# One set of statistics for two norms, edge sums in five places a block, one-hots one place ahead

## The diff under test

The first pass computes the statistics of a chunk once: the second norm's divisor is worked out from the variance of the first, as sqrt((1 + eps) var + eps squared), and both normalised tiles are written from the raw rows. The two bias rows of the second pass are each split in three bf16 parts, and added by one bf16 product with three rows of ones, where a float32 product with one row was used. The first steps of the sort that belonged to the second pass move to its start. In the third pass the chunks are of 2, then eleven times 4, then 3 tiles. Each block's edges are summed in five places, one group of four tiles in each (the last place takes what is left over), alternating between two banks of PSUM; VectorE makes a whole group's one-hots with two broadcast operations, one place before TensorE uses them, in two buffers. The gather's indices are stored to DRAM, and loaded again group by group; the row numbers are kept as bytes.

```diff
--- before.py
+++ after.py
@@ -34,14 +34,17 @@
...
-GROUP_SHIFT = GROUP.bit_length() - 1
-MAX_GROUPS = (P * EC + FILLERS * P * TILES) // GROUP + 2 * BLOCKS + 1
-MAX_ROUNDS = -(-GT * MAX_GROUPS // RING)
+IN_RING = 4
+RING = IN_RING * GT
...
+        def c_ahead(eng, first, step, last):
+
+            first()
+            step(0, 0, LEAD, CT)
+            with eng.Fori(0, C_LOOPED) as it:
+                for q in (0, 1):
+                    step(it * 2 + (1 + q), 1 - q, CT, CT)
+            step(CHUNKS - 2, (CHUNKS - 2) % 2, CT, TAIL_C)
+            last(CHUNKS - 1, (CHUNKS - 1) % 2, TAIL_C)
+
+        def block_no(i, k):
+
+            return k if isinstance(i, int) and i == 0 else i * CT + (LEAD - CT + k)
+
+        def c_rows(a, i, nt):
+
+            return a[bass.ds(block_no(i, 0) * P, nt * P), :].rearrange("(t p) d -> p t d", p=P)
+
+        idx_parts = ((x1[0], 0, HEAD_T), (x1[1], HEAD_T, MID_T), (cx, MID_T, TT))
+        assert max(z - a for _, a, z in idx_parts) <= CT * D
+
+        def block_starts(eng, n0, n):
+
+            return [eng.value_load(group_i[0:1, bass.ds(n0 + q, 1)], min_val=0, max_val=MAX_GROUPS) for q in range(n)]
+
+        def groups_of(eng, starts, j, s_, group):
+
+            if s_ < SLOTS - 1:
+                group(starts[j] + s_, 0)
+            else:
+                with eng.Fori(starts[j] + s_, starts[j + 1]) as q:
+                    group(q, 1)
+
+        def places(nt_next):
+
+            blocks = CT if nt_next == CT else nt_next - 1
+            return [(e_, w_, j, s_) for e_ in range(EXP) for w_ in range(3) for j in range(blocks) for s_ in range(SLOTS)
+                    if j * PER_STEP + s_ == e_ * 3 + w_]
 
         block = ctx.enter_context(nc.Block())
 
@@ -361,18 +405,15 @@
             rounds = pool.value_load(rounds_i[0:1, 0:1], min_val=2, max_val=MAX_ROUNDS)
...
             def gather_round(r, first):
-                for j in range(RING):
-                    half = j // HALF
-                    if j % HALF == 0:
-                        pool.wait_ge(idx_staged[half], (r + 1) * 16)
-                    if j % SUB == 0:
-                        if not first:
-                            pool.wait_ge(tiles_used, r * RING + j + SUB - RING + GT)
-                        pool.sem_inc(pool_go, 1)
-                    pool.indirect_dma_start(
-                        ring[:, j, :], None, xn_rows,
-                        bass.IndirectOffsetOnAxis(ap=gather_idx[:, half, j % HALF:j % HALF + 1], axis=0),
-                    ).then_inc(gathered[j // SUB], 16)
+                for g in range(IN_RING):
+                    pool.wait_ge(idx_staged[g], (r + 1) * 16)
+                    if not first:
+                        pool.wait_ge(groups_used, r * IN_RING + (g + 1 - IN_RING + 2))
+                    pool.sem_inc(pool_go, 1)
+                    for t in range(GT):
+                        pool.indirect_dma_start(
+                            ring[:, g * GT + t, :], None, xn_rows,
+                            bass.IndirectOffsetOnAxis(ap=gather_idx[:, g, t:t + 1], axis=0)).then_inc(gathered[g], 16)
 
             gather_round(0, True)
...
-            def norm(i, b, k):
-                act.wait_ge(ax_stats, 2 * i + k + 1)
-                nc.scalar.activation(sd[:, :], mv[:, :, 1], ACT.Sqrt, bias=eps_ln[:, 0:1]).then_inc(ax_sd, 1)
+            def norm(i):
+
+                act.wait_ge(ax_stats, i + 1)
+                nc.scalar.activation(sds[:, 0, :], mv[:, :, 1], ACT.Sqrt, bias=eps_ln[:, 0:1])
+                nc.scalar.activation(sds[:, 1, :], mv[:, :, 1], ACT.Sqrt, scale=1.0 + LN_EPS,
+                                     bias=eps_twice[:, 0:1]).then_inc(ax_sd, 1)
...
                     for f in range(KF):
                         mm(tile(0, j), qT[:, f, j * P:(j + 1) * P], kvw[:, f, :], start=f == 0, stop=False)
-                    ins = mm(tile(0, j), ones[0:1, :], bo_row[0:1, :], start=False, stop=True)
+                    ins = mm(tile(0, j), bias_ones[:, :], bias_rows[:, 0, :], start=False, stop=True)
...
-            pe.sem_inc(tiles_used, GT)
-
-            def block_sum(i, k, half):
-
-                a, z = half_block(pe, i, k, half)
-                if half == 0:
-                    pe.wait_ge(block_read, i * CT + k + 1)
-                    mm(ps[:, 6, 0:D], zero_row[0:1, 0:P], zero_row[0:1, 0:D], start=True, stop=False)
-                with pe.Fori(a, z) as q:
+            pe.sem_inc(groups_used, 2)
+
+            def block_sum(n, starts, j, s_, buf):
+
+                sums = ps[:, 6 + buf[0], 0:D]
+                if s_ == 0:
+                    if not (isinstance(n, int) and n < 2):
+                        pe.wait_ge(block_read, n)
+                    mm(sums, zero_row[0:1, 0:P], zero_row[0:1, 0:D], start=True, stop=False)
+
+                def group(q, again):
+                    pe.wait_ge(rows_ready, q + 1)
+                    pe.wait_ge(select_ready, q + 1)
                     for t in range(GT):
-                        if t == 0:
-                            pe.wait_ge(rows_ready, (q + 1) * GT)
-                        pe.wait_ge(select_ready, q * GT + t + 1)
-                        mm(ps[:, 6, 0:D], select[:, t, :], ring[:, bass.ds((q % (RING // GT)) * GT + t, 1), :],
-                           start=False, stop=False).then_inc(tiles_used, 1)
-                if half:
-                    mm(ps[:, 6, 0:D], zero_row[0:1, 0:P], zero_row[0:1, 0:D], start=False, stop=True).then_inc(block_sums, 1)
...
                         first(i, e + 1, w)
-                    if between:
-                        between(e, 0)
-                    if next_input and e == EXP - 1:
-                        pe.wait_ge(high_ready, relu_no(i, 1, e) + KF)
-                        turn_x2(i + 1)
-                    second(i, e, w)
-                    if between:
-                        between(e, 1)
                     if e == 0:
                         pe.wait_ge(wT_ready, i + 1)
+                    if slot:
+                        slot(e, 0)
+                    if next_nt and e == EXP - 1:
+                        pe.wait_ge(high_ready, relu_no(i, 1, e) + KF)
+                        turn_x2(i + 1, next_nt)
+                    second(i, e, w)
+                    if slot:
+                        slot(e, 1)
+                    if e == 0:
                         pe.wait_ge(y_added, i * (EXP + 1) + 1)
                         for j in range(nt):
                             ins = mm(tile(4, j), wT[:, j * P:(j + 1) * P], ebo_s[:, :], start=True, stop=True)
                         ins.then_inc(bias_ps, 1)
                     else:
-                        if next_input and e == EXP - 1:
-                            router(i + 1)
+                        if next_nt and e == EXP - 1:
+                            router(i + 1, next_nt)
                         third(i, e - 1, nt)
+                    if slot:
+                        slot(e, 2)
 
             def c_first():
-                for k in range(CT):
-                    block_sum(0, k, 0)
-                    block_sum(0, k, 1)
-                turn_x2(0)
-                router(0)
+                starts = block_starts(pe, 0, LEAD + 2)
+                for n in range(LEAD):
+                    for s_ in range(SLOTS):
+                        block_sum(n, starts, n, s_, (n % 2, (n + s_ + 1) % 2))
+                turn_x2(0, LEAD)
+                router(0, LEAD)
+                for s_ in range(SLOTS):
...
+            def c_step(i, b, nt, nt_next):
+                at_, starts = places(nt_next), {}
+
+                def slot(e, w_):
+                    for e_, x_, j, s_ in at_:
+                        if (e_, x_) == (e, w_):
+                            n = block_no(i + 1, j + 1)
+                            if s_ == 0:
+                                starts[j], starts[j + 1] = block_starts(pe, n, 2)
+                            block_sum(n, starts, j, s_, ((j + 1) % 2, (j + s_) % 2))
...
@@ -1204,6 +1272,18 @@
                 link(V.tensor_tensor(bn_t[:, k, :], bn_t[:, k, :], bn_s[:, k, :], ALU.mult))
                 link(V.tensor_tensor(bn_t[:, k, :], bn_t[:, k, :], be_, ALU.add))
             v.sem_inc(bn_ready, 2)
+            V.memset(bias_ones[:, :], 1.0)
...
+            row = ident[0:BIAS_PARTS, 0:BIAS_PARTS]
+            link(V.tensor_scalar(bias_of[:, :, :], bias_part[0][:, :, :], row[:, 0:1], None, ALU.mult))
+            link(V.scalar_tensor_tensor(out=bias_of[:, :, :], in0=bias_part[1][:, :, :], scalar=row[:, 1:2],
+                                        in1=bias_of[:, :, :], op0=ALU.mult, op1=ALU.add))
+            V.scalar_tensor_tensor(out=bias_rows[:, :, :], in0=bias_part[2][:, :, :], scalar=row[:, 2:3],
+                                   in1=bias_of[:, :, :], op0=ALU.mult, op1=ALU.add).then_inc(bias_ready, 1)
...
                 row_stats(xa[b], CT, stats, mv, ax_stats)
                 sort_steps(sort)
-                v.wait_ge(ax_sd, 2 * i + 1)
```

(178 more changed lines are left out.)

244 lines of the change are left out of this document (125 added, 119 removed).

## What the kernel has to compute

```python
xn = _layernorm(x)                                   # (x - m) / sqrt(v + 1e-5)
gnn = segment_sum(edge_weight[:, None] * xn[dst], src, num_segments=6250)
h = linear_no_attn(layernorm(xn, ln1_w, ln1_b), Wx, bx, Wq, Wk, Wv, Wo, bo) + xn   # 8 heads of 32
y = gelu(layernorm(h, ln2_w, ln2_b) @ W1.T + b1)     # 256 -> 1024
x = x + gnn + (y @ W2.T + b2 + h)
z = _layernorm(x)
w = softmax(mean(z[None], 0) @ Wr + br)              # one row of 8 shares for each node
h = relu(bn(einsum('bfd,edh->bfeh', z[None], W1e) + b1e))
h = relu(bn(einsum('bfeh,ehk->bfek', h, W2e) + b2e))
x = x + einsum('bfed,fe->bfd', einsum('bfeh,ehd->bfed', h, Woe) + boe, w)[0]
```

## Where the time went without the edit

| What | Value |
|---|---|
| time, median of three | 2511.89 us |
| profiled execution: its time, its span | 2513.11 us, 2511.0 us |
| busy in the span: PE, DVE, ACT, POOL | 86%, 53% (1343.9 us), 41%, 53% |
| first pass, 65 to 377 us | PE busy 190.8 of 312 us |
| VectorE there: statistics of normalised rows (stats<-xa_n); all aggregations (mv<-stats); all reciprocals | 15.5 us; 8.7 us; 4.5 us |
| TensorE there, waiting for VectorE's sums (PE L806 <- DVE gT L1259) | 86.0 us in 12 waits |
| second pass, 377 to 879 us, PE busy from 600 to 879 us | 274.66 of 279 us |
| scatter of edges: last one starts at, its DMA ends at | 882.87 us, 884.96 us |
| two gathers in a row start at | 894.62 us, 895.89 us |
| between the passes, 879 to 1010 us, PE busy; granted clock | 62.3 of 131 us; 0.63 to 0.76 |
| third pass, 1600 to 2000 us, PE, DVE, POOL busy | 375.49, 219.20, 256.23 of 400 us |

### Profiler output for the unedited kernel

How to read it: one execution, slowest core, us unless ns; L and a number is a source line. 1 busy time by engine, 2 the same in 40 slices (tenths; PEclk the granted TensorE clock), 3 DMA queues, 4 the chain that set the end, 5 groups by cost and what they waited for, 6 DMA issues and landing times.

```text
span 2511.0 us, 36984 instructions
## 1 busy us (share of the span) xinstructions
PE 2159.2 (86%) x10197; PEld 1638.0 (65%) x10198; DVE 1343.9 (54%) x3284; ACT 1034.4 (41%) x1622; POOL 1329.6 (53%) x1356
## 2 busy tenths in 40 slices
PE   1666659999999945899999999899999899989998
PEld 1444436666666623677777777777777777777777
DVE  7888736663233224455555555555555555555555
ACT  4555525443333320334434443444344434343446
POOL 4930000005777767575757565666666575757540
PEclk9888859999999967899999999999999999999999
DMA  4222111112231133333333333333333333433370
GB/s 134 80 80 74 52 51 43 58 42 70 69 98 59 56 109 105 87 103 89 101 87 102 92 94 93 94 99 87 100 87 108 88 98 87 106 89 99 90 65 11
DMA packets 138299, 209.45 MB, mean 83 GB/s; under 512 B 47548, under 2 KB 101168, under 8 KB 138032
## 3 DMA queue, kind: packets, MB, share of 16 engines
q0 software_dynamic: 55840, 133.15, 20.6%
q10 hardware_dynamic: 57228, 66.83, 8.2%
q1 hardware_dynamic: 25092, 7.73, 1.4%
HBM read 177.88 MB, written 29.21 MB: 82 GB/s over the span
## 4 chain that ended last, share of the span: by engine, by line
PE 46%; POOL 16%; issue 13%; DVE 11%; ACT 8%; DMA 3%; DVEq 2%; ACTq 0%; POOLq 0%; SPq 0%
PE ps L928 15%; POOL edge_table L355 9%; POOL ring L372 7%; PE ps L958 4%; PE ps L960 4%; PE ps L959 3%; PE ps L883 3%; DMA ring<-xn_rows,gather_idx 3%; ACT h_h L703 3%; PE ps L984 3%; PE ps L985 2%; PE ps L986 2%; ACT whole L702 2%; PE ps L806 2%; PE ps L875 1%
## 5 line engine op out<-in xcount | busy, mean ns | idle before, releaser
L372 POOL DMA_INDIRECT ring<-xn_rows,gather_idx x1008 | 991.3, 983 | 560.2 <-issue 289.7
L702 ACT ACTIVATE whole<-ps,bn_t,bn_s 128x512 f32<-128x512 f32 (+1 forms) x416 | 320.2, 770 | 809.1 <-PE ps L960 690.3
L928 PE MATMUL ps<-ring,select 128*128 x2000 | 511.3, 406 | 115.6 <-SPq L431 64.2
L928 PEld LDWEIGHTS ps<-ring,select 128*128 128x128 f32 x2000 | 374.9, 198 | 235.3 <-issue 182.4
L355 POOL DMA_INDIRECT edge_table<-units,adr x233 | 229.0, 983 | 505.3 <-DVE adr L1195 431.9
L1365 DVE TENSOR_SCALAR select<-iota,row_of,recs 128x128 f32<-128x128 f32 x1000 | 297.2, 357 | 255.8 <-PE ps L928 186.5
L1411 DVE TENSOR_TENSOR h_l<-whole,h_h 128x512 fp32r<-128x512 f32 (+1 forms) x416 | 272.6, 673 | 204.3 <-ACT h_h L703 203.0
L703 ACT ACTIVATE h_h<-ps,bn_t,bn_s 128x512 fp32r<-128x512 f32 (+1 forms) x416 | 317.6, 763 | 0.0
L1404 DVE SCALAR_TENSOR_TENSOR x<-ps,rt,x 128x256 f32<-128x256 f32 x392 | 163.1, 477 | 163.1 <-PE ps L986 156.6
L984 PE MATMUL ps<-ew_h,h_h 128*128 128x256 f32 x784 | 231.2, 295 | 4.7 <-DVE x L1404 4.7
L985 PE MATMUL ps<-ew_l,h_h 128*128 128x256 f32 x784 | 220.9, 282 | 0.0
(11 more groups left out here) (217 smaller groups left out, 2897.4 us busy)
## 6 DMA issues: line engine op xcount, KB each, us to landing
ring<-xn_rows,gather_idx POOLq DMA_INDIRECT x1008, 2.8
xa<-in_x ACTq DMA_DIRECT2D x26, 512.0 KB, 3.7
xn_rows<-xa_n ACTq DMA_DIRECT2D x13, 512.0 KB, 3.8
xmid<-xmT ACTq DMA_DIRECT2D x13, 512.0 KB, 2.7
xmT<-xmid ACTq DMA_DIRECT2D x13, 512.0 KB, 6.2
xa_n<-xn_rows ACTq DMA_DIRECT2D x13, 512.0 KB, 6.3
cx<-xm_rows ACTq DMA_DIRECT2D x13, 512.0 KB, 4.7
xm_rows<-xa ACTq DMA_DIRECT2D x12, 512.0 KB, 3.5
```

Of the source, the lines that this page charges most:

```text
L372: pool.indirect_dma_start(ring[:, j, :], None, xn_rows, bass.IndirectOffsetOnAxis(ap=gather_idx[:, half, j % HALF:j % HALF + 1], axis=0),) ...
L702: nc.scalar.activation(whole[:, half, 0:w], src_, func, **k)
L928: mm(ps[:, 6, 0:D], select[:, t, :], ring[:, bass.ds((q % (RING // GT)) * GT + t, 1), :], start=False, stop=False).then_inc(tiles_used, 1)
```

## On the chip

Run time went down by 6.8%.

The kernel after takes 2340.6 us (2337.75 to 2348.62), against 2511.86 us for the kernel before in the same comparison: a ratio of 0.9325, with a 95% interval of 0.93 to 0.9349. The profiled execution took 2342.47 us, with a span of 2340.7 us.

The account below looks back on a forecast made before the run. VectorE's chain bounds the first pass, TensorE the second and third, gathers the stretch between; 24 - 8 + 45 + 34 + 50 + 18 - 10 = 153 us, from 2511.89 to about 2359. Predicted 2360 us, range 2300 to 2430.

Parts of the forecast that it names:

- spreading the edge sums evenly and making one-hots a place ahead: Third pass: should win 50 us of about 80 us that TensorE waits for gathered rows and one-hots.
- 128 columns less of expert work: Third pass: experts work on 128 columns less, about 18 us won.
- the bias products: Second pass: 94 three-row bf16 products at an estimated 0.1 us replace one-row ones; 45 us won with overlap.
- the scatter would follow: Beside the second pass: the scatter starts one step, some 38 us, earlier, so it keeps up with the shorter pass.
- three blocks of gathers in place of four: Between second and third pass: at 1.26 us a gather, one block less saves 25 us.
- statistics and router lying under the third block's gathers: Between second and third pass: this work is hidden under the third block's gather, 13 us more saved.
- the index's way through DRAM: Between second and third pass: taking the gather's index through DRAM gives 4 us back.
- the shared statistics: First pass: taking the second statistics from the first removes half the aggregations and reciprocals, about 24 us won.
- the sort steps at the start of the second pass: Five sort steps moved into the start of the second pass, estimated at 8 us lost.
- The way in which I had seen the time end slower: Third pass: whole-group one-hots delay VectorE's low parts, costing 330 us, time about 2535 us; slower had chance 0.05.

## Looking back

### Why the prediction was right in its sum, and which terms were off

The main cause of the 171 us is not one change but four that act on one stretch each: 35.6 us in the first pass, most of it from taking the statistics once (26.2 us); 41.0 us in the second, from the three-row bf16 bias products; 34.9 us between the second and third, where one block less is gathered ahead of the first expert and the scatter no longer sets the first gather; 58.8 us in the third, from edge sums in five places with one-hots made ahead. The prediction had 16, 45, 34 and 58 us, 153 in all. It was 19.6 us short in the first pass, 4.0 us over in the second, and within 1 us of the other two, which makes its miss of 17 us. In these last two the totals came out, but not the terms that they were added up from: that part of the agreement is luck.

The third pass: I had argued that spreading the edge sums evenly and making one-hots a place ahead would win 50 of about 80 us of TensorE's waits, and that 128 columns less of expert work would win 18 us. TensorE's idle time ahead of the edge sums fell by 30.4 us (73.4 to 43.0). Its busy time fell by 37.0 us (1393.71 to 1356.75), about twice what I had put down for the columns, and its other idle time grew by 8.5 us. What the rest of the busy time is was not tried. From the start of one chunk to the same point five chunks later, the kernel before took 616.28 us (1020.32 to 1636.60), 123.3 us a chunk, and the kernel after 582.97 us (1017.89 to 1600.86), 116.6. The runs in between, measured in the same way:

| Places a block | One-hots | Look-ahead | us a chunk | Third pass, us |
|---|---|---|---|---|
| two (kernel before) | by the tile | no | 123.3 | 1495.5 |
| two | by the group | no | 138.3 | 1686.4 |
| five | by the group | no | 122.0 | 1494.5 |
| five (kernel after) | by the group | one place | 116.6 | 1436.7 |
| five | by the tile | no | 115.8 | 1426.6 |

With one-hots by the group and nothing else changed, five places in the stead of two are worth 16 us a chunk. With five places and one-hots by the tile, as the kernel before made them, the third pass took 1426.6 us and the kernel 2326.8 us, without any look-ahead. Making a whole group with two operations costs about what the look-ahead gives back: without look-ahead it took the kernel to 2396.7 us. TensorE can start on a tile's one-hot after 0.36 us and on a group's only after about 1.54 us. The first and last row of the table also differ in the chunks' sizes, the second bank, the second buffer of one-hots and the way of the indices, so the 7.5 us between them are not all the places'. No run has two places with one-hots by the tile and these other changes, so the share of the places in that form stays open. Nor does the third pass show the one-hots by the tile to be better than the kernel after: with the same program text it took 1436.7, 1434.5 and 1424.2 us in three kernels, and 1426.6 us lies among them.

Two terms of the third pass went past the estimate in opposite ways. Full chunks gained 6.7 us each, some 67 us over the ten in the middle. But the first chunk, with two tiles in place of four, still sums four blocks, and TensorE waited 20.7 us there for gathered rows; I had not counted that.

The second pass: I had counted 45 us for the bias products, at an estimated 0.1 us for each new one, and it shrank by 41.0 us. From its start to the next one's, such a product went from 0.62 to 0.21 us. That the scatter would follow, since the sort ends a step earlier, was the step that let the gain count. With the bias product alone in the kernel before, the second pass shrank by as much (509.4 to 468.7 us), but the kernel only by 10.6 us, to 2500.3 us, as the first gather waits for the scatter. With the change whole but the sort steps left in their old places the time was 2374.1 us, 33 us more, though TensorE's second pass ended earlier by 4.2 us.

Between the passes: 34 us were forecast, 34.9 measured, by other shares. I had counted 25 us for three blocks of gathers in place of four, 13 us for statistics and router lying under the third block's gathers, and 4 us lost on the index's way through DRAM. From the first gather to the landing of the last rows needed it was 103.3 us before (892.71 to 996.05) and is 90.3 us now (811.40 to 901.68), 13.1 us less: the ring was full, and GpSimd waited 9.3 us for TensorE to come back from the router. From there to the first expert it was 19.5 us before and is 2.4 us now, 17.1 us less. From the end of the second pass to the first gather it was 16.4 us and is 11.6 us, 4.7 us less and not 4 us more, as the scatter is no longer what ends last.

The first pass: for the shared statistics I had counted 24 us; with them taken twice again the first pass grew by 26.2 us. For the sort steps at the start of the second pass I had taken off 8 us, and this term was too large: without them the first pass took 327.0 us, with them 328.3 to 331.3 us in the kernels that share its text, so they cost 1.3 to 4.3 us. VectorE had waited there for TensorE anyway (15.9 us for the attention's sums before the change, 1.5 us after). The rest of the miss is a gain that I had not counted at all. With the statistics taken twice, the first pass was still 9.5 us shorter than in the kernel before, sort steps included. From one chunk's transposes on TensorE to the next one's the first pass took 21.4 us before, 20.3 in that run, and 18.2 with the whole change, on the mean of eleven chunks. I put most of these 9.5 us down to the new order of sort steps and attention sums, but that was not tried alone, and the cause is not shown.

The way in which I had seen the time end slower was whole-group one-hots that delay VectorE's low parts (of the split activations) by 1.5 us at each of 20 places in 11 chunks, 330 us, and a time of 2535 us. The sum does not hold: 330 us on top of the 2359 us are 2689 us. The delay did not show either: in the kernel after, and in the three runs that change places or one-hots, no low part is among the waits of TensorE. What whole-group one-hots cost is TensorE's wait for the one-hots themselves: with two places and no look-ahead the third pass held 199.0 us of it, and the kernel took 2594.7 us, 83 us above the kernel before. The change contained its remedy.

### What to carry to other kernels

Where two engines meet at a buffer, see how long the first usable piece takes to make, not only the sum of the work: fewer, larger operations (two of 0.69 us for four of 0.36 us) delayed the consumer, and needed a place of look-ahead to break even. With the whole-group form, five small places beat two large ones by 16 us a chunk. A ring that is full hands one engine's delay on to the next: here 9.3 us without a gather while TensorE was at the router. A pass that one engine fills may still not set the end: a gain of 41 us there was worth 10.6 us until the chain beside it, sort and scatter, had been moved as well.

### What the runs showed of the hardware

- A float32 product with one row and 256 columns, alone between products of other operands, took 0.62 us from its start to the next one (389.69 to 390.31 us in the kernel before), longer than a float32 product with 128 rows of the same width: 0.46 us, eight of them in 3.65 us (386.04 to 389.69). The bf16 product with three rows, in the same place, took 0.21 us (353.84 to 354.05 us in the kernel after). The Trainium skill, page "FP8 and Floating Point Precision", section "TensorE Precision Notes", has four passes for true float32; the time of this bias product fell by a ratio of 3.0, and the measurement decides.
- A lower clock went with short waits: in the run with two places and whole groups TensorE waited 1.56 us at a time for one-hots, up to 4.4 us, the mean granted clock of the pass was 0.94, against 0.98 and 0.99 in the others, and its busy time grew by 64.9 us for the same work. That the waits brought the clock down was not tried.
- The third pass of the same program text ran in 1424.2 to 1436.7 us, with mean clocks of 0.99 and 0.98. Why they differ was not tried. A difference under about 12 us between kernels of this length is better read from the stretch that was changed than from the total.
